# Gate stage of an eight-core hybrid kernel: constants loaded one block earlier, and the third gate pooled, convolved and sent ahead of the other two

## What was changed

The loads of the constants (batch mean matrix, scales, shifts, convolution biases, gamma, banded weights) are issued in the block of the output projection, ahead of the gate stage, into tiles that live through both. To make room, the projection's tile `oT` takes the first columns of X2, which is idle until the gate stage. In the gate stage the pooling of gate 3 comes first on VectorE, then that of gate 1, then the copy of the transposed gate 3 that is sent to HBM, then the pooling of gate 2. TensorE convolves gate 3, then gate 1, then gate 2, each as soon as its own pooling is there; the two halves of gates 1 and 2 now alternate within each tap. The copy of gate 1 into the sum of gates is merged with the addition of gate 2.

```diff
@@ -575,7 +575,8 @@
         w_here, turned, copied, projected, added = map(sem, ("w_here", "turned", "copied", "projected", "added"))
         wp = sb("wp", [P, C])
         bp = sb("bp", [P, 1])
-        oT = sb("oT", [P, 2, TB])
+
+        oT = core.idle_tile[:, 0:2 * TB].rearrange("p (k t) -> p k t", k=2)
         PER = TB // QT
         with nc.Block() as block:
             @block.sync
@@ -583,6 +584,7 @@
                 for b in range(B):
                     sp.dma_start(wp[rows(b), :], w_proj).then_inc(w_here, 16)
                     sp.dma_start(bp[rows(b), :], b_proj).then_inc(w_here, 16)
+                gate_constants.load(sp, core)
 
             @block.tensor
             def _(pe):
@@ -624,7 +626,39 @@
 
 
 
-def triplet_gates(nc, core, bands, bn_w, bn_b, conv_b, gamma, gate_scratch, X2):
+CONV_TAPS = 2 * CK
+
+
+class GateConstants:
+
+
+    def __init__(self, nc, ctx, bands, bn_w, bn_b, conv_b, gamma):
+        held = StageSemaphores(nc, ctx)
+        self.given = (bands, bn_w, bn_b, conv_b, gamma)
+        self.loaded, self.band_loaded = held("tg_loaded"), held("tg_band_loaded")
+
+        def sb(what, shape):
+            return ctx.enter_context(nc.sbuf_tensor(f"tg_{what}", shape, F32))
+        self.col, self.cb, self.batch_mean = sb("col", [P, 12]), sb("cb", [P, 3]), sb("batch_mean", [P, P])
+        self.band_back = sb("band_back", [C, 3, CONV_TAPS, C])
+
+    def load(self, sp, core):
+        bands, bn_w, bn_b, conv_b, gamma = self.given
+        col, loaded = self.col, self.loaded
+        sp.dma_start(self.batch_mean[:], core.consts["batch_mean"]).then_inc(loaded, 16)
+        for b in range(B):
+            sp.dma_start(col[rows(b), 6:7], bn_w).then_inc(loaded, 16)
+            sp.dma_start(col[rows(b), 7:8], bn_b).then_inc(loaded, 16)
+        for g in range(3):
+            sp.dma_start(self.cb[:, g:g + 1], conv_b[g].partition_broadcast(P)).then_inc(loaded, 16)
+        sp.dma_start(col[:, 8:9], gamma.partition_broadcast(P)).then_inc(loaded, 16)
+        for g in range(3):
+            sp.dma_start(self.band_back[:, g, :, :], bass.AP(bands.tensor, g * CONV_TAPS * BAND,
+                                                             [[1, C], [BAND, CONV_TAPS], [1, C]])
+                         ).then_inc(self.band_loaded, 16)
+
+
+def triplet_gates(nc, core, given, gate_scratch, X2):
 
 
     YH = HH // HALVES
@@ -641,17 +675,16 @@
 
         def pb(what, shape):
             return ctx.enter_context(nc.psum_tensor(f"tg_{what}", shape, F32))
-        loaded, band_loaded, band_turned = sem("loaded"), sem("band_loaded"), sem("band_turned")
+        loaded, band_loaded, band_turned = given.loaded, given.band_loaded, sem("band_turned")
         stats, pe_stats, act_stats, chain, normed, padded = map(
             sem, ("stats", "pe_stats", "act_stats", "chain", "normed", "padded"))
-        turned, pooled3, pooled12, conv_done, gate_ready, g3_turned, g3_copied, g3_stored, g3_loaded, mixed = map(
-            sem, ("turned", "pooled3", "pooled12", "conv_done", "gate_ready", "g3_turned", "g3_copied", "g3_stored",
+        third, pooled1, pooled2 = sem("third"), sem("pooled1"), sem("pooled2")
+        turned, pooled3, conv_done, gate_ready, g3_turned, g3_copied, g3_stored, g3_loaded, mixed = map(
+            sem, ("turned", "pooled3", "conv_done", "gate_ready", "g3_turned", "g3_copied", "g3_stored",
                   "g3_loaded", "mixed"))
-        col = sb("col", [P, 12])
-        cb = sb("cb", [P, 3])
-        batch_mean = sb("batch_mean", [P, P])
+        col, cb, batch_mean, band_back = given.col, given.cb, given.batch_mean, given.band_back
         halves_moved = sem("halves_moved")
-        band_back, band = (sb(w, [C, 3, NK, C]) for w in ("band_back", "band"))
+        band = sb("band", [C, 3, NK, C])
         z1 = sb("z1", [C, 2, PADW])
         z2 = sb("z2", [C, 2, PADW])
         z3 = sb("z3", [WW, 2, HH + CK - 1])
@@ -673,17 +706,6 @@
         with nc.Block() as block:
             @block.sync
             def _(sp):
-                sp.dma_start(batch_mean[:], core.consts["batch_mean"]).then_inc(loaded, 16)
-                for b in range(B):
-                    sp.dma_start(col[rows(b), 6:7], bn_w).then_inc(loaded, 16)
-                    sp.dma_start(col[rows(b), 7:8], bn_b).then_inc(loaded, 16)
-                for g in range(3):
-                    sp.dma_start(cb[:, g:g + 1], conv_b[g].partition_broadcast(P)).then_inc(loaded, 16)
-                sp.dma_start(col[:, 8:9], gamma.partition_broadcast(P)).then_inc(loaded, 16)
-
-                for g in range(3):
-                    sp.dma_start(band_back[:, g, :, :], bass.AP(bands.tensor, g * NK * BAND, [[1, C], [BAND, NK], [1, C]])
-                                 ).then_inc(band_loaded, 16)
                 for h in range(HALVES):
                     sp.dma_start(X2[rows(h), :], X[0:C, ALL.n * h:ALL.n * (h + 1)]).then_inc(halves_moved, 16)
                 sp.wait_ge(normed, 1)
@@ -730,13 +752,6 @@
                 dve.wait_ge(padded, 3)
                 q = CK // 2
                 by_w = own.rearrange("p (h w) -> p w h", h=HH)
-                link(dve.tensor_reduce(z1[:, 0, q:q + WW], by_w, AX.X, ALU.max))
-                link(dve.tensor_reduce(z1[:, 1, q:q + WW], by_w, AX.X, ALU.add))
-                link(dve.tensor_scalar(z1[:, 1, q:q + WW], z1[:, 1, q:q + WW], 1.0 / HH, None, ALU.mult))
-                link(dve.tensor_reduce(z2[:, 0, q:q + HH], Xhw, AX.X, ALU.max))
-                link(dve.tensor_reduce(z2[:, 1, q:q + HH], Xhw, AX.X, ALU.add))
-                dve.tensor_scalar(z2[:, 1, q:q + HH], z2[:, 1, q:q + HH], 1.0 / WW, None,
-                                  ALU.mult).then_inc(pooled12, 1)
                 for n in range(HH // RH):
                     dve.wait_ge(turned, n + 1)
                     h = slice(q + RH * n, q + RH * n + RH)
@@ -746,16 +761,27 @@
                 dve.wait_ge(pooled3, HH // RH)
                 dve.wait_ge(chain, done[0])
                 dve.tensor_scalar(z3[:, 1, q:q + HH], z3[:, 1, q:q + HH], 1.0 / C, None, ALU.mult).then_inc(pooled3, 1)
-                link(dve.tensor_scalar(col[:, 9:10], col[:, 8:9], 1.0 / 3.0, None, ALU.mult))
+                dve.tensor_scalar(col[:, 9:10], col[:, 8:9], 1.0 / 3.0, None, ALU.mult).then_inc(third, 1)
+                dve.tensor_reduce(z1[:, 0, q:q + WW], by_w, AX.X, ALU.max).then_inc(pooled1, 1)
+                dve.tensor_reduce(z1[:, 1, q:q + WW], by_w, AX.X, ALU.add).then_inc(pooled1, 1)
+                dve.wait_ge(pooled1, 2)
+                dve.tensor_scalar(z1[:, 1, q:q + WW], z1[:, 1, q:q + WW], 1.0 / HH, None, ALU.mult).then_inc(pooled1, 1)
+
                 dve.wait_ge(g3_turned, 1)
                 dve.tensor_copy(g3t[:], psG[0:HH, 2, 256:256 + WW]).then_inc(g3_copied, 1)
-                dve.wait_ge(gate_ready, 2)
+                dve.tensor_reduce(z2[:, 0, q:q + HH], Xhw, AX.X, ALU.max).then_inc(pooled2, 1)
+                dve.tensor_reduce(z2[:, 1, q:q + HH], Xhw, AX.X, ALU.add).then_inc(pooled2, 1)
+                dve.wait_ge(pooled2, 2)
+                dve.tensor_scalar(z2[:, 1, q:q + HH], z2[:, 1, q:q + HH], 1.0 / WW, None,
+                                  ALU.mult).then_inc(pooled2, 1)
+                dve.wait_ge(gate_ready, 3)
                 dve.wait_ge(halves_moved, 16 * 2 * HALVES)
                 by_rows = gates.rearrange("p (h w) -> p h w", h=YH)
-                link(dve.tensor_copy(by_rows, g1[:].unsqueeze(1).to_broadcast([P, YH, WW])))
-                link(dve.tensor_tensor(by_rows, by_rows, g2[:].unsqueeze(2).to_broadcast([P, YH, WW]), ALU.add))
+                link(dve.tensor_tensor(by_rows, g1[:].unsqueeze(1).to_broadcast([P, YH, WW]),
+                                       g2[:].unsqueeze(2).to_broadcast([P, YH, WW]), ALU.add))
                 dve.wait_ge(g3_loaded, 16 * HALVES)
                 link(dve.tensor_tensor(gates, gates, g3b[:], ALU.add))
+                dve.wait_ge(third, 1)
                 link(dve.scalar_tensor_tensor(gates, gates, col[:, 9:10], TH, ALU.mult, ALU.mult))
                 dve.tensor_tensor(X2[:], X2[:], gates, ALU.add).then_inc(mixed, 1)
 
@@ -767,11 +793,12 @@
                 act.activation(col[:, 3:4], ps[:, 1, 0:1], ACT.Sqrt, bias=core.eps[:]).then_inc(act_stats, 1)
                 act.wait_ge(loaded, 16 * (LOADS + 1))
                 act.wait_ge(conv_done, 1)
-                act.activation(g1[:], psG[:, 0, 0:WW], ACT.Sigmoid, bias=cb[:, 0:1]).then_inc(gate_ready, 1)
-                act.activation(g2[:], psG[:, 1, 0:YH], ACT.Sigmoid, bias=cb[:, 1:2]).then_inc(gate_ready, 1)
-                act.wait_ge(conv_done, 2)
                 act.activation(g3[:], psG[0:WW, 2, 0:HH], ACT.Sigmoid,
                                bias=cb[0:WW, 2:3]).then_inc(gate_ready, 1)
+                act.wait_ge(conv_done, 2)
+                act.activation(g1[:], psG[:, 0, 0:WW], ACT.Sigmoid, bias=cb[:, 0:1]).then_inc(gate_ready, 1)
+                act.wait_ge(conv_done, 3)
```

(32 more changed lines are left out.)

## The program it belongs to

```python
def _conv7(z, w, b): ...            # 7x7 convolution, padding 3, two channels in, one out
def _zpool(z): return stack([z.max(axis=1), z.mean(axis=1)], axis=1)
def _gate(x, w, b): return sigmoid(_conv7(_zpool(x), w, b))

mean, var = x.mean(axis=(0, 2, 3)), x.var(axis=(0, 2, 3))
x_norm = (x - mean) * rsqrt(var + EPS) * bn_w + bn_b
o1 = x_norm * g1   # g1: gate pooled over h, one value for each (c, w)
o2 = x_norm * g2   # g2: gate pooled over w, one value for each (c, h)
o3 = x_norm * g3   # g3: gate pooled over c, one value for each (h, w)
out = x + gamma * (o1 + o2 + o3) / 3.0
```

## The kernel as it stood

| | |
|---|---|
| median of 3 runs | 2395.29 us (2394.64 to 2400.13) |
| profiled execution | 2393.04 us |
| span of the slowest core (core 4) in it | 2391.3 us (cores: 2378.4 to 2391.3) |
| busy share of the span: PE, VectorE, ScalarE, GpSimd | 88%, 67%, 57%, 48% |
| gate stage on core 4, first to last instruction | 458.3 to 532.2 us |
| granted TensorE clock, core 4, 483 to 520 us | 0.50 |
| granted TensorE clock, core 4, 600 to 700 us | 0.99 |

### One profiled run, no edit

How to read it: one execution, slowest core, us unless ns; L and a number is a source line. 1 busy time by engine, 2 the same in 40 slices (tenths; PEclk the granted TensorE clock), 3 DMA queues, 4 the chain that set the end, 5 groups by cost and what they waited for, 6 DMA issues and landing times. The chain is left out here.

```text
span 2391.3 us, 45996 instructions; the slowest of 8 cores (2378.4 to 2391.3 us)
## 1 busy us (share of the span) xinstructions
PE 2105.5 (88%) x15641; PEld 1307.9 (55%) x15641; DVE 1613.6 (67%) x3990; ACT 1357.6 (57%) x3011; POOL 1140.4 (48%) x1039
## 2 busy tenths in 40 slices
PE   7799999448999999999999999999486898999984
PEld 4577777236655555555555555555144555555542
DVE  4687888366777777787777778786044664777742
ACT  2688888202666666666666666666212553366661
POOL 3112110000999999889999999999402002000000
PEclk7899999556999999999999999999776997799995
DMA  5222231112112212031221202110203001122101
GB/s 175 39 48 45 45 55 29 28 33 54 36 30 58 50 41 67 11 79 27 62 51 41 67 15 79 27 55 13 82 29 70 1 1 23 16 32 29 26 20 26
DMA packets 101009, 102.61 MB, mean 43 GB/s; under 512 B 71287, under 2 KB 89496, under 8 KB 97768
## 3 DMA queue, kind: packets, MB, share of 16 engines
q1 hardware_dynamic: 100776, 99.67, 18.5%
HBM read 44.37 MB, written 26.63 MB: 30 GB/s over the span
## 5 line engine op out<-in xcount | busy, mean ns | idle before, releaser
L1624 DVE TENSOR_REDUCE a_part_max<-a_psM 128x1 f32<-128x448 f32 (+1 forms) x1600 | 983.8, 672 | 297.7 <-PE a_psM L1490 296.9
L1597 ACT ACTIVATE a_prob<-a_psS 128x448 f32<-128x448 f32 (+1 forms) x1800 | 821.7, 541 | 363.8 <-PE a_psS L1504 358.7
L1504 PE MATMUL a_psS<-a_QS,a_KS 97*128 97x448 f32 (+1 forms) x1800 | 675.7, 392 | 9.8 <-DMA a_QS<-a_neg 5.5
L1490 PE MATMUL a_psM<-a_KS,a_QS 96*128 96x448 f32 (+1 forms) x1792 | 662.2, 392 | 20.0 <-DVE a_part_max L1624 14.1
L1398 POOL TENSOR_TENSOR a_sums<-a_sums,a_prob 128x448 f32<-128x448 f32 x448 | 521.7, 1165 | 64.3
L1398 POOL TENSOR_TENSOR a_sums<-a_prob 128x448 f32<-128x448 f32 x448 | 511.1, 1161 | 34.9 <-ACT a_prob L1597 34.8
L1504 PEld LDWEIGHTS a_psS<-a_QS,a_KS 97*128 97x128 f32 x1800 | 340.1, 191 | 266.8 <-ACT a_prob L1597 142.4
L1519 PE MATMUL a_psO<-a_prob,a_V 128*32 128x448 f32 (+1 forms) x3456 | 399.5, 545 | 0.0
L1490 PEld LDWEIGHTS a_psM<-a_KS,a_QS 96*128 96x128 f32 (+1 forms) x1792 | 336.4, 192 | 112.3 <-DVE a_part_max L1624 75.4
L525 ACT ACTIVATE na_S<-na_S,na_low 112x280 f32<-112x280 f32 x448 | 223.3, 524 | 42.2 <-DVE na_low L557 40.0
L459 PE MATMUL na_psT<-ident,na_S 112*100 112x112 f32 (+1 forms) x1344 | 203.1, 264 | 17.6 <-ACT na_probT L513 12.0
(11 more groups left out here) (282 smaller groups left out, 1864.9 us busy)
## 6 DMA issues: line engine op xcount, KB each, us to landing
scratch_a_part<-a_O SPq DMA_DIRECT2D x56, 224.0 KB
a_sides<-scratch_a_part SPq DMA_DIRECT2D x8, 1568.0 KB, 7.4
scratch_na_qk<-room SPq DMA_DIRECT2D x14, 448.0 KB, 4.4
na_QS<-scratch_na_qk SPq DMA_DIRECT2D x64, 98.0 KB
na_KS<-scratch_na_qk SPq DMA_DIRECT2D x64, 98.0 KB
a_KS<-a_k_hi SPq DMA_DIRECT2D x16, 392.0 KB, 5.1
a_QS<-a_q_hi SPq DMA_DIRECT2D x16, 392.0 KB, 6.3
scratch_a_den<-a_D SPq DMA_DIRECT2D x224, 1.8 KB
```

The lines of the kernel that those rows point to most:

```text
L1490: mm = pe.matmul(psM[0:QC, bank + i, 0:KB], QS[u % qk.bufs][SPLIT_ROWS, QC * c:QC * (c + 1)], KS[u % qk.bufs][SPLIT_ROWS, KB * kb:KB * (kb ...
L1504: pe.matmul(psS[:, n % RING, 0:TB], KS[u % qk.bufs][r, P * c:P * (c + 1)], QS[u % qk.bufs][r, TB * s:TB * (s + 1)], start=True, stop=True) ...
L1597: act.activation(prob[:, n % PROBS, :], psS[:, n % RING, 0:TB], ACT.Exp, scale=scale).then_inc(exp_done, 1)
L1624: dve.tensor_reduce(part_max[0:QC, seg[0] % 2, at:at + len(pairs)], psM[0:QC, bank:bank + len(pairs), 0:KB], AX.X, ALU.max).then_inc(item_ ...
```

## Measured

Run time went down by 1.0%.

The changed kernel took 2373.22 us (median of 4 runs); the ratio to the kernel before, run beside it, is 0.9898 with a 95% interval of 0.9878 to 0.9917. On the 2395.29 us of before that is 24.4 us less, between 20 and 29. The kernel is faster by more than 0.3%.

A forecast was written before the change was run, and what follows sets the result against it. The prediction took the gate stage's one chain between VectorE and TensorE as the bound: 5.6 us at its head plus 11.7 us until gate 3 is added make 17.3, so 2395.3 - 17.3 = 2378.0 us, range 2372 to 2385.

The forecast's parts named there:

- the constants: Head of the gate stage: the first matmul no longer waits for the last constant; about 5.6 us go.
- the part behind the normalisation: Gate stage, from the poolings on: gate 3 is added at 515.0 instead of 526.7, 11.7 us earlier.
- one chain between VectorE and TensorE: Gate stage: the two engines hand one chain to each other, nothing else beside it; its loss is the kernel's.
- The pooling of gate 3 behind the first transposes: Gate stage: transposes are waited for 1.2 us (an estimate), then gate 3 is pooled until about 487.2.
- the hidden convolutions of gates 3 and 1: TensorE in the gate stage: gate 1's convolution is done by 505.2, before gate 2 is pooled at 506.6.
- the trip through HBM that ends last no more: Gate 3 leaves at 499.5, returns at 507.7 by the old trip of 8.2 us, no longer ending last.
- the convolution of gate 2 at the old pace: Behind the poolings: half of 11.4 us with the few matmuls missing from the row, ending at 512.5.
- the poolings: VectorE in the gate stage: gate 3 pooled until about 487.2, gate 1 until 499.3, gate 2 at 506.6.
- the hand-over over ScalarE: Behind gate 2's convolution: sigmoid and hand-over take 0.7 us before the merged addition of 1.8.
- alternating halves could break the overlap of weight loads and matmuls: Convolutions of gates 1 and 2: about 0.3 us per matmul instead of 0.1, about 2398 us; chance of slower 0.02.

## Review

### Why the prediction was right, and which terms were off

**Main cause.** The kernel gained because the gate stage's serial chain, from VectorE's first sum to its last pass, got shorter: from 72.7 us to 53.0 us in the mean of the cores, 19.7 us. The largest part, a little under half, is the order: with gate 3 pooled, convolved and sent last again, and all else as changed, the stage took 62.0 us, 9.0 us more. Loading the constants a block earlier, alone, took it from 72.7 to 68.2 us. The remaining 6.2 us (68.2 to 62.0) are mostly the alternating halves, which alone were worth 4.9 us in the old order; what the finer signals between the engines add was not tried alone. The merged addition has no part in the 6.2 us, for with gate 3 last VectorE waits 6.11 us behind it; it can pay only together with the new order, by about the 0.96 us of the pass that it removes (an estimate). The new order alone, without the other parts, was not tried.

**The direction and the time.** Predicted were 2378 us in a range of 2372 to 2385, faster by more than 0.3% with a chance of 0.93. Measured were 2373.22 us and a ratio of 0.9898 (0.9878 to 0.9917). The range held the time near its lower end; the forecast gain of 17.3 us lies below the measured 20 to 29. Two terms missed in opposite directions and partly cancelled: the constants were 1.3 us too large for the mean of the cores, the part behind the normalisation 3.6 us too small. With the 19.7 us that the stage gained the sum would have given 2375.6 us; the rest of the way to 2373.22 lies outside the stage, where the prediction had no term.

**Where the chain is bound.** That this stage is one chain between VectorE and TensorE, and that what it loses the kernel loses, held. VectorE pools for 27.7 us, as before (27.9, from 477.15 to 505.01), and nearly everything else moved under that.

**The constants, 5.6 us predicted.** The prediction took the wait of the first matmul for the last constant as the gain. Right in kind, too large as a figure for the kernel. It was read from core 4, where the sums waited longest; from the first sum to the first pooling the cores took 16.7 to 18.8 us before, 17.5 in the mean, and 13.2 on all of them with early constants. That is 4.3 us in the mean, and the stage gained 4.5.

**The order, 11.7 us predicted behind the normalisation.** The prediction moved gate 3's pooling, convolution and trip through HBM under the pooling of the other gates and added up what is left until gate 3 is added. Measured from the start of the first pooling before (477.15) and the end of the normalisation after (470.70, when the transposes start) to the addition of gate 3: 49.6 us on core 4 before, 34.3 on core 5 after, 15.3 us less. The prediction left 37.9 (477.15 to 515.0), 3.6 us too much. The pooling of gate 3 behind the first transposes, the hidden convolutions of gates 3 and 1, and the trip through HBM that ends last no more all came as said. The trip has slack: with gate 3 sent 6.9 us later the stage lost only 3.0 us.

**The step that failed: the convolution of gate 2 at the old pace.** I took half of the 11.4 us row, 5.9 us, for the one convolution left behind the poolings. It took 3.2 us, so 2.7 of the 3.6 us are this term; 0.6 came from the poolings, which ended a little earlier than summed, and 0.3 from the hand-over over ScalarE. I had seen the changed loop only as a risk, that alternating halves could break the overlap of weight loads and matmuls and bring about 2398 us. The opposite holds. With the halves one after the other again the convolution took 5.77 us and the stage 55.5. In the kernel before, alternating the halves alone took its 112 matmuls from 11.4 to 6.2 us; alternating the two gates instead, in different PSUM banks but the same half of the partitions, left them at 11.5. So matmuls that write different halves of the output partitions run side by side, weight loads included. That both halves use the same weights in turn is not needed for it: in the kernel before, where its convolutions change the half between different weights, the starts of the matmuls close up from 107 ns to 6 ns. This is what the Trainium skill says under "TensorEngine Tiling (Array Packing)", section "Key Properties": "Different tiles can execute LdWeights and Matmul in parallel". The Trainium skill's table on the same page, in the section "64×64 Mode (4 tiles)", gives the output halves 0 to 63 and 64 to 127 to different tiles. The traces agree: 55 ns for each matmul (6.18 us / 112) against 104 ns (5.84 us / 56), where each lasts about 300 ns either way.

**What is left over.** The stage explains 19.7 of the 24.4 us between the mean spans of the eight cores in the two traces. The other 4.7 us lie outside, and I do not put them down to the change. The mean span less the stage was 2311.3 us before and 2306.6 after, but the experiments spread from 2301.1 (constants alone) to 2312.6 (gate 3 last) with no relation to what they changed. With gates 1 and 2 alternating in the kernel before, which left the stage at 72.9 us, the mean span was 5.2 us shorter all the same. Over 19 further executions of the kernel before, this mean span ran from 2376.2 to 2389.0 us (2382.0 in the mean), over three of the changed kernel from 2356.4 to 2362.1 us (2359.4). That is 22.6 us, 2.9 more than the stage gained. What moves this part from run to run goes with the clock. Over the traces of eight kernels with eight cores each, the span behind the stage was longer on cores that had spent more of it at a granted clock of 0.5 (1.2 GHz), by about 0.32 us for each us. The time at that clock behind the stage was 292.9 us in the mean before and 284.5 after, which at that rate makes 2.7 of the 4.7 us. Whether a shorter stage shifts these episodes was not tried.

### What to carry to other kernels

Where a result must cross partitions through HBM, produce it first and give the long local work to the engines behind it; then count what still stands behind the last of the local work, for that is the new end. An in-order engine counts twice in such a plan: with gate 3 last, finished inputs waited 7.1 us (489.1 to 496.2) because TensorE had transposes of another gate ahead of them. When a change swaps two loops around small matmuls, price both directions: whether neighbours in the queue write the same half of the output partitions decided a factor of 1.8 here.

### What the runs showed of the hardware that I had not expected

- 64-row, 64-column float32 matmuls with their weight loads ran at 104 ns each in one output half and at 55 ns when the halves alternated, at a granted clock of 0.50, although both halves read the same input partitions 0 to 63 and the same band. With one half after the other their starts lay 106 or 107 ns apart; with the halves alternating, 7 and 100 ns in turn. The width made no difference: 56 matmuls of 56 columns and 56 of 28 columns took 3.24 and 3.19 us.
- The round trip of gate 3 through HBM, a store of 12 KB and two broadcast loads of 392 KB each, took 7.4 to 10.7 us over the eight cores of one execution, and 7.8 to 8.5 us in the kernel before. A chain that waits for it inherits this spread.
